# Two-layer image tower on one core: first layer's queries and keys split and stacked apart, next image's convolution moved among the row scores

## The diff under test

The first layer's queries and keys are split in two pieces (`PIECES`), queries first, each with its own counts; SyncE stacks the queries' parts, then the keys'. The read of the next image's columns stands behind the stacking instead of ahead of it. VectorE splits the queries ahead of `split_max`, the keys where both were split. The convolution goes behind `ternary`, between the row-score groups 3 and 4 (in the first image behind group 7), and ScalarE's `edge_maps` behind `turned` and `key_values`. Fillers: 20 ahead of image 1's convolution and 8 ahead of the row scores of images 1 to 6 go away; the first image's 8 become 30.

```diff
+PIECES = (2, 1)
+def piece(L, k):
+    width = 4 // PIECES[L]
+    return slice(width * k, width * k + width)
...
-            def stack_part(b, L, pi):
+            def part_ready(b, L, k, pi):
                 if pi == 0:
-                    sp.wait_ge(high[L], b + 1)
+                    sp.wait_ge(high[L], b * PIECES[L] + (k + 1))
                 else:
-                    sp.wait_ge(rest[L], b * 3 + (1 + pi))
...
+            def stack_queries_keys(b):
+                for qk in range(2):
+                    for pi in range(PARTS):
+                        part_ready(b, 0, qk, pi)
+                        for row in (ROWS_OF_PART, KEY_ROWS_OF_PART)[qk][pi]:
+                            stack0(qk, row, pi)
...
-                    else:
-                        read_columns(i + 3)
                 if here[2]:
-                    for pi in range(PARTS):
-                        stack_part(i + 2, 0, pi)
+                    stack_queries_keys(i + 2)
+                if here[2] and here[3]:
+                    read_columns(i + 3)
...
                     query_max(i - 1, 0)
                     query_max(i - 1, 1)
+                if here[1]:
+                    split_high(i + 1, 0, 0)
+                    split_middle(i + 1, 0, 0)
+                    split_low(i + 1, 0, 0)
+                if here[-1]:
                     split_max(i - 1, 1)
                 if here[0]:
                     normalise(i, 0)
                 if here[1]:
-                    split_high(i + 1, 0)
-                    split_middle(i + 1, 0)
-                    split_low(i + 1, 0)
+                    split_high(i + 1, 0, 1)
+                    split_middle(i + 1, 0, 1)
+                    split_low(i + 1, 0, 1)
...
                     biased(i, 0, 0)
+                    high_parts(i, 0, 0)
                 if here[-1]:
                     heads_to_sbuf(i - 1, 0)
                 if here[0]:
                     biased(i, 0, 1)
-                    high_parts(i, 0)
+                    high_parts(i, 0, 1)
...
-                if here[1]:
-                    edge_maps(i + 1)
...
                     turned(i - 1, 1)
                 if here[-2]:
                     key_values(i - 2)
+                if here[1]:
+                    edge_maps(i + 1)
...
-                    if isinstance(b, int) and b == 1:
-                        keep_busy(edges[:, 0, :], 20)
...
                         if first(b):
-                            keep_busy(dst[:, 0, :], 8)
+                            keep_busy(dst[:, 0, :], 30)
                         if last_image(b):
                             keep_busy(dst[:, 0, :], 16)
-                        if not first(b) and not last_image(b):
-                            keep_busy(dst[:, 0, :], 8)
...
                     project(i, -1, 0)
-                if here[1]:
-                    conv(i, 1, 0)
-                if here[1]:
-                    conv(i, 1, 1)
...
                     ternary(i, -1)
+                if here[1] and not first(i):
+                    conv(i, 1, 0)
+                    conv(i, 1, 1)
                 if here[-2]:
                     query_features(i, -2, 0)
                     turn_key_values(i, -2)
...
                     row_scores(i, 0, (6, 7))
+                if here[1] and first(i):
+                    conv(i, 1, 0)
+                    conv(i, 1, 1)
```

More of the change, by code:

```diff
@@ L379, in stack1, with stack_features @@
                 sp.dma_start(dst, parts[1][:, pi].rearrange("p c s -> p (c s)")).then_inc(stack_in[1], 16)
-            def stack_part(b, L, pi):
+            def part_ready(b, L, k, pi):
                 if pi == 0:
-                    sp.wait_ge(high[L], b + 1)
+                    sp.wait_ge(high[L], b * PIECES[L] + (k + 1))
                 else:
-                    sp.wait_ge(rest[L], b * 3 + (1 + pi))
-                for row in ROWS_OF_PART[pi]:
-                    if L == 0:
-                        stack0(0, row, pi)
-                    else:
+                    sp.wait_ge(rest[L], (b * PIECES[L] + k) * 3 + (1 + pi))
+            def stack_queries_keys(b):
[4 more added lines that the diff above has]
+                            stack0(qk, row, pi)
+            def stack_features(b):
+                for pi in range(PARTS):
+                    part_ready(b, 1, 0, pi)
+                    for row in ROWS_OF_PART[pi]:
                         stack1(row, pi)
-                if L == 0:
-                    for row in KEY_ROWS_OF_PART[pi]:
-                        stack0(1, row, pi)
             def send_max(b, L):
@@ L453, in step @@
                 if here[0]:
-                    for pi in range(PARTS):
-                        stack_part(i, 1, pi)
+                    stack_features(i)
                 if here[3]:
@@ L462, in step @@
                         early_weights()
-                    else:
-                        read_columns(i + 3)
                 if here[2]:
-                    for pi in range(PARTS):
-                        stack_part(i + 2, 0, pi)
+                    stack_queries_keys(i + 2)
+                if here[2] and here[3]:
+                    read_columns(i + 3)
+                if here[2]:
                     if first(i + 1):
@@ L668, in values, with split_high, split_middle, split_low @@
                 v.tensor_tensor(va[L][:, :, :, 0:HD], src, bias, ALU.add).then_inc(v_done[L], 1)
[L670 to L681, removed]
+            def split_high(b, L, k):
+                dve.wait_ge(high[L], b * PIECES[L] + (k + 1))
+                v.tensor_tensor(qkf[L][:, piece(L, k)], qkf[L][:, piece(L, k)], parts[L][:, 0, piece(L, k)],
+                                ALU.subtract).then_inc(rest[L], 1)
+            def split_middle(b, L, k):
+                dve.wait_ge(rest[L], (b * PIECES[L] + k) * 3 + 1)
+                v.tensor_copy(parts[L][:, 1, piece(L, k)], qkf[L][:, piece(L, k)]).then_inc(rest[L], 1)
+            def split_low(b, L, k):
+                dve.wait_ge(rest[L], (b * PIECES[L] + k) * 3 + 2)
+                v.tensor_tensor(parts[L][:, 2, piece(L, k)], qkf[L][:, piece(L, k)], parts[L][:, 1, piece(L, k)],
+                                ALU.subtract).then_inc(rest[L], 1)
             def split_max(b, L):
@@ L822, in step @@
                 if here[-1]:
-                    split_high(i - 1, 1)
+                    split_high(i - 1, 1, 0)
                 if here[1]:
@@ L830, in step @@
                 if here[-1]:
-                    split_middle(i - 1, 1)
-                    split_low(i - 1, 1)
+                    split_middle(i - 1, 1, 0)
+                    split_low(i - 1, 1, 0)
                 if here[-2]:
@@ L898, in biased, with high_parts @@
                                  scale=0.25 if qk == 1 and L == 0 else 1.0).then_inc(qk_f32[L], 1)
-            def high_parts(b, L):
-                act.wait_ge(qk_f32[L], b * 4 + 4)
-                a.activation(parts[L][:, 0], qkf[L][:], ACT.Copy).then_inc(high[L], 1)
+            def high_parts(b, L, k):
+                act.wait_ge(qk_f32[L], b * 4 + piece(L, k).stop)
+                a.activation(parts[L][:, 0, piece(L, k)], qkf[L][:, piece(L, k)], ACT.Copy).then_inc(high[L], 1)
             def max_rows(b, L):
@@ L984, in step @@
                     key_exp(i - 2, 1)
-                if here[1]:
-                    edge_maps(i + 1)
-                    if first(i + 1):
-                        clip_exponents()
                 if here[0] and first(i - 1):
@@ L994, in step @@
                     key_values(i - 2)
+                if here[1]:
+                    edge_maps(i + 1)
+                    if first(i + 1):
+                        clip_exponents()
+                if here[-2]:
                     query_exp(i - 2, 0)
@@ L1006, in step @@
                     biased(i - 1, 1, 1)
-                    high_parts(i - 1, 1)
+                    high_parts(i - 1, 1, 0)
                 if here[-2]:
```

## What the kernel has to compute

```python
gray = einsum('bchw,c->bhw', x, GRAY_W)                    # (8, 256, 256)
edges = conv(gray, scharr)                                 # 3x3, two channels
h = abs(edges).sum(channels) / 2                           # 256 tokens of 256 per image
# layer 0, attention: 16 heads of 16
q, k, v = split(layernorm(h) @ w_qkv + b_qkv)
attn = softmax(0.25 * q @ k.T)                             # float32
h = h + (attn @ v) @ w_proj + b_proj
h = h + layernorm(h) @ ternary(weight).T
# layer 1, attention with 64 features a head
q, k, v = split(layernorm(h) @ W_qkv.T + b_qkv)
q1 = exp(q @ pm.T - rowmax + eps); k1 = exp(k @ pm.T - rowmax + eps)
h = h + (q1 @ (k1.T @ v) / (q1 @ sum(k1))) @ W_proj.T + b_proj
h = h + gated_feed_forward(layernorm(h))                   # fake-quantised, all images at once
```

## Baseline

| what | value |
|---|---|
| time, median of 3 runs | 524.37 us |
| time of the profiled execution | 524.72 us |
| its span in the profile | 522.9 us |
| TensorE busy | 453.3 us (87%) |
| VectorE busy | 392.1 us (75%) |
| ScalarE busy | 246.7 us (47%) |
| mean granted TensorE clock | 0.977 |

### One profiled run, no edit

The page is one execution under the profiler, slowest core; times in us unless marked ns, Lnnn a source line. Parts: engine busy times, 40 slices in busy tenths (PEclk is TensorE's granted clock), DMA queues, the critical chain, the costliest instruction groups (busy, mean ns, idle before and its releaser), DMA issues. The chain is left out here.

```text
span 522.9 us, 10421 instructions
## 1 busy us (share of the span) xinstructions
PE 453.3 (87%) x4041; PEld 299.6 (57%) x4041; DVE 392.1 (75%) x729; ACT 246.7 (47%) x329; POOL 67.9 (13%) x119
## 2 busy tenths in 40 slices
PE   5887898789899899989989999998997787878775
PEld 1353366557577567757656775765675554433354
DVE  1355895947996998799699879969967356289977
ACT  1120364174457347445734744563373422258593
POOL 6000101010111102011110201111010010013300
PEclk9997789899999999999999999999999998999999
DMA  3779325156415605541670552144050050000004
GB/s 112 183 155 310 101 71 137 60 124 154 116 50 147 164 33 123 139 127 36 145 178 30 122 135 71 30 94 124 1 124 3 1 121 3 0 2 0 0 21 140
DMA packets 45091, 48.26 MB, mean 92 GB/s; under 512 B 5634, under 2 KB 38148, under 8 KB 45060
## 3 DMA queue, kind: packets, MB, share of 16 engines
q1 hardware_dynamic: 45006, 47.78, 35.5%
q10 hardware_dynamic: 54, 0.05, 0.0%
HBM read 18.03 MB, written 4.21 MB: 43 GB/s over the span
## 5 line engine op out<-in xcount | busy, mean ns | idle before, releaser
L700 DVE TENSOR_REDUCE negm<-score 128x4 f32<-128x1024 f32 x64 | 75.7, 1218 | 17.1 <-PE score L1128 16.0
L913 ACT ACTIVATE pt<-score 128x1024 f32<-128x1024 f32 x64 | 62.1, 1025 | 14.4 <-PE score L1159 13.6
L1083 PE MATMUL bank<-xt,wqkv 128*128 128x256 f32 x256 | 62.4, 393 | 1.6 <-ACT xt L884 1.6
L1083 PEld LDWEIGHTS bank<-xt,wqkv 128*128 128x128 f32 x256 | 47.8, 194 | 14.6 <-issue 7.7
L1128 PE MATMUL score<-ks,qs 96*128 96x256 bf16 x256 | 38.7, 285 | 15.1 <-DMA ks<-parts 7.7
L530 POOL TENSOR_TENSOR hb<-h,bproj 128x512 f32<-128x512 f32 x16 | 20.4, 1273 | 210.5 <-DVE h L744 134.3
L896 ACT ACTIVATE qkf<-bank,bqk 128x256 f32<-128x256 f32 x64 | 26.7, 467 | 30.1 <-PE bank L1083 30.1
L1159 PE MATMUL score<-qs,ks 99*128 99x256 bf16 x256 | 36.4, 280 | 5.0 <-DMA qs<-mt 2.8
L1128 PEld LDWEIGHTS score<-ks,qs 96*128 96x128 bf16 x256 | 22.1, 100 | 30.3 <-DMA ks<-parts 11.2
L918 ACT ACTIVATE kp<-kp,small 128x1024 f32<-128x1024 f32 x16 | 18.4, 1149 | 44.2 <-DVE kp L715 44.2
L1142 PE MATMUL heads_out<-pt,va 128*32 128x256 f32 x512 | 35.6, 397 | 0.0
(11 more groups left out here) (171 smaller groups left out, 854.2 us busy)
## 6 DMA issues: line engine op xcount, KB each, us to landing
qks<-parts SPq DMA_DIRECT2D x48, 256.0 KB, 4.3
xin<-in_x SPq DMA_DIRECT2D x8, 768.0 KB, 5.1
columns<-padded_gray SPq DMA_DIRECT2D x24, 256.0 KB
qs<-parts SPq DMA_DIRECT2D x48, 128.0 KB, 2.5
ks<-parts SPq DMA_DIRECT2D x48, 128.0 KB, 2.5
padded_gray<-gpad SPq DMA_DIRECT2D x8, 258.0 KB, 2.6
out_h<-hall SPq DMA_DIRECT2D x8, 256.0 KB, 2.1
wqkv<-in_L_attn_w_qkv SPq DMA_DIRECT2D x1, 768.0 KB, 6.8
```

The source lines that it names most:

```text
L700: v.tensor_reduce(negm[0][:, t, n:n + 4], score[g % 2][:, :, :].rearrange("p a (b s) -> p (a b) s", b=2), AX.X, ALU.max, negate=True).then ...
L913: a.activation(pt[:, g % 4].rearrange("p h t s -> p h (t s)"), score[g % 2][:, :, :], ACT.Exp).then_inc(exp_done, 1)
L1083: last = mm(dst[:, c * S:(c + 1) * S], wqkv[L][:, kc, col:col + P], xt[:, kc, :], start=(kc == 0), stop=(kc == KC - 1))
```

## Expected

VectorE's chain behind the first layer's projection was taken to hold TensorE. The sum: 524.4 us, plus 8.3 for six images, minus 0.5 (last image), minus 1.5 (first image), plus about 2.5 (clock): 533 us, range 524 to 545.

## On the chip

Slower: a run takes 3.7% more time than it did.

The changed kernel took 545.5 us (median; 542.9 to 548.5 in four runs) beside 527.5 us before (the median of four, one of them disturbed; the other three have a median of 524.4) in the first comparison; the ratio of the two is 1.0368, with a 95% interval of 1.0322 to 1.0415. The disturbed execution, of 759.62 us, is left out of the ratio. The change makes the kernel some 20 us slower.

A forecast was written before the change was run, and what follows sets the result against it.

The forecast's parts named there:

- the mechanism of the middle image: Each middle image: 4.8 us leave TensorE's gap, about 0.55 us are won, the displaced convolution costs 1.93; net 1.4 us slower.
- the clock: Nearly idle TensorE, over 4 us an image without filler: a slow stretch adding 1 to 2 us, counted at a third.
- the earlier stack: Before the first row scores of a middle image: the 0.96 us wait is hardly more than VectorE's price.
- The win of 0.55 us by an earlier residual: Behind the first layer's projection: VectorE's splits are done sooner, its residual starts at the projection's end, winning about 0.55 us.
- The convolution's 1.93 us an image: Moved among the row scores, where TensorE has no such gap, the once hidden convolution costs its 1.93 us.
- The first image's 1 to 2 us: In the first image the earlier stack may save 1 to 2 us, counted as 1.5 in the sum.
- The faster case: Stack's wait holds the step, convolution fits small waits: about 1.5 us won per middle image, 514 us; over 2% faster: 0.10.

## Review

### Why the prediction was wrong

The prediction was 533 us, with a range of 524 to 545; the kernel took 545.5. The direction held, and so did the mechanism of the middle image; one term of the sum, the clock, was far too small, and three others were too favourable.

**The main cause.** The changed kernel takes the convolution out of the one gap in which TensorE waits for VectorE, between the first layer's projection and the turning (the transpose of the normalised tokens), and takes the fillers, products that no one reads, out as well. The convolution then lies on TensorE's path in full, and the emptied gap brings the clock down for the work behind it. With the convolution (and the read of its columns and the edge maps) put back alone, the kernel took 532.1 us, 13.5 us less than with the change; with fillers alone in the gap it took 537.7, 7.9 less. The kernel before took 524.9. The two together are 21.4 us, against 20.6 that the change cost. They needn't add up so well: with the convolution back the mean granted clock rose too, to 0.945 to 0.961 from 0.939 to 0.944, so its 13.5 us may hold some of the clock's share.

**That the earlier stack would be worth little** was right. The reasoning was that VectorE's chain behind the projection (residual, statistics, shift of the last key features, normalising) holds the next score buffer and the next tokens. In the changed kernel the stack was there 3.08 us behind the projection's start, where it had been 6.62, and TensorE then waited 3.04 us for VectorE. With fillers in the gap the turning came 7.38 us behind the projection's start; with the split and its stacking order alone in the kernel before, where the stack landed 3.6 us later, it came at 7.37. That kernel took 525.5 us, with an interval that holds no change at all.

**The win of 0.55 us by an earlier residual** came out at 0.16 us an image (projection to next turning, 7.56 us where it had been 7.72), and at 0.34 with the gap filled. The difference comes from the second score group just ahead of the turning, four products that took 1.03 us, not 0.61, at the low clock.

**The convolution's 1.93 us an image** were right, but a second piece was left out. ScalarE's edge maps (1.02 us), put ahead of the query exponentials, made row-score group 4 wait longer: from the query features to that group are 2.22 us, and were 1.84, 0.38 more. With the gap filled the clock was full, and the stretch from convolution to group 4 was 4.09 us, against 1.84 without the convolution: 2.25 us an image is what the move costs at full clock, not 1.93.

**The step that failed is the clock.** The prediction named a slow stretch behind the emptied gap, 1 to 2 us an image, but counted it at a third, 2.5 us in all. The row that it rested on, the convolution at 3.52 us behind a wait of 2.05 us at the start, against 1.93 elsewhere, already showed how real it was. In one middle image, the work between the turning and the convolution took 6.45 us at a granted clock of 0.63, where it takes 4.53 at full clock: 1.92 us. All five middle images of the changed kernel's profiled execution had the low clock in this work, at 0.63 to 0.78, and lost 7.6 us by it. With fillers in the gap it was 4.53 again, and the kernel 7.9 us faster (6.6, if the changed kernel's time is taken by its ratio to the kernel before), about three times the term. Of the 12.5 us that the sum was short, the clock is thus some 5.4. The rest lies in smaller terms, by the figures above and below: the edge maps' wait (1.9), the residual (1.3) and the first image (3.1). TensorE worked 1.48 us of a gap of 5.63 us; before, it worked 4.83 of 5.83, and 1.9 of these were fillers. They looked like 1.9 us to be saved, but with them alone removed the kernel before became slower by 1%, 530.7 us.

The Trainium skill, "TensorE: Matmul & The Clock Gate", section "HAM oscillation — how this bites in real kernels", describes a kernel whose waits between short bursts of products drop the engine to half rate, so that each next burst starts cold. The traces agree in part: behind the gap the clock was 0.63 to 0.78 in the changed kernel's middle images, and 1.00 with the gap filled. It did not come behind every wait: the kernel before without its fillers had images at 0.71 and at 1.00.

**The first image's 1 to 2 us** did not come. Its row scores did start sooner, at 41.10 instead of 44.31 us, but the maxima's rows then waited 4.02 us for their transfer, and in the profiled executions the first ternary product started at 94.22 us where it had started at 92.60, so some 1.6 us were lost. The clock had a part in it again: TensorE waited 3.32 us for VectorE's normalised heads, and the projection behind that wait took 3.47 us where it had taken 1.97.

**The faster case**, in which the stack's wait holds the step, VectorE's chain closes up by a microsecond or more and the convolution finds room, is ruled out: the chain closed up by 0.34 us at full clock, wherever the stack landed, and the convolution's new place cost 2.25 us an image.

### What to carry to other kernels

A wait that names a transfer is only worth as much as the next condition leaves: look for the engine that would hold the same consumer next, and sum up its chain before paying for an earlier transfer. Real work that sits in such a gap is free there; moved out, it cost more than its full length here (2.25 us for 1.93), so move it out only where another gap takes it in. Before fillers are removed from a gap, count the work behind the gap at the lower clock as the likely case, and read the granted clock of that work, not that of the gap alone.

### What the runs showed of the hardware

The clock did not fall behind every such wait. In the kernel before without the eight fillers, a wait of 2.72 us was followed by a stretch at 0.64 in one image; two images later, behind a wait of 2.59 us and the same work, the clock stayed at 1.00 (TensorE's timeline of that image, then its stretches):

```profile
319.55 1.27 PE L1126 MATMUL score<-ks,qs 96*128 96x256 bf16 x8 [2.59 <-DMA ks<-parts]
320.85 0.66 PE L1039 MATMUL bank<-ident,xn 128*128 128x128 f32 x4
```

```profile
315.50:319.30 3.80, 1.46 (x28) 0.63 (x20) 3.72 (x10) 1.15 (x1) 2.17 (x3) 1.00 0.71 193
319.30:324.00 4.70, 4.37 (x86) 3.12 (x87) 4.59 (x6) 2.84 (x4) 0.00 (x0) 1.00 0.01 3
```

In the image between the two, behind a wait of 2.75 us, the turning was still at full clock and the products behind it were not (the 64 products on `kp,va` took 1.10 us at full clock in the kernel before):

```profile
272.40 1.11 PE L1126 MATMUL score<-ks,qs 96*128 96x256 bf16 x8 [2.75 <-DMA ks<-parts]
273.55 0.66 PE L1039 MATMUL bank<-ident,xn 128*128 128x128 f32 x4
274.17 1.94 PE L1216 MATMUL bank<-kp,va 128*32 128x64 f32 x64
```

So the turning's four products, 1.05 us or 0.66, tell the level only while they run. From the turning to the query features, three of the five middle images of this execution took 5.48 to 5.95 us, at a granted clock of 0.71 to 0.76, and two took 4.45 and 4.54 at 1.00. This makes the time of this kernel uncertain: its executions ran from 525.6 us, at a mean granted clock of 0.974, to 531.3, at 0.961.

SyncE's stacking copies landed later behind other copies. Those of the key parts took 2.4 us (median) from issue to landing in a middle image of the kernel before and of the changed one. Where the split was put in alone, or the convolution with its column reads put back, they were issued right behind the column reads; the DMA share from their first issue to the row scores was 1.13 and 1.12, where it had been 0.74, and the median was 4.1 and 4.2 us. Putting the column reads behind the stack thus did make the stack land sooner; VectorE's chain left nothing to gain by it.
